# Up projection for all tokens first, then a down projection by Strassen's algorithm with 7 products for 8

## What was changed

The kernel is cut into two phases. In the first, `up` runs for all 16 groups, and the gated `p_t` of each group is stored in DRAM (`p_dram`, 2 MB a group). During groups 1 to 4 B is turned, scaled by 2, combined into seven blocks, split into hi and lo, and stored in DRAM (`w_dram`, 14.7 MB). In the second phase, which reuses the SBUF space of the first, pairs of 128-token tiles are read back (`p32`, 1 MB a pair). VectorE makes four sums of blocks (S1 to S4), ScalarE and VectorE split seven operands, TensorE does seven products of 12 matmuls a pair, and VectorE adds each running sum into the residual in `io`. Three PSUM chains (two banks each) collect the products; a product that continues a chain waits for the earlier addition that reads it. The hardware loop is gone: all is unrolled. Outputs leave as 1 MB stores.

```diff
+    p_dram = nc.dram_tensor("p_dram", [NG, P, MC, G], F32, kind="Internal").ap()
+    w_dram = nc.dram_tensor("w_dram", [PROD, P, 2, HK, BANK], F32, kind="Internal").ap()
...
+            b_w = sb2("b_w", [P, PROD, 2, HK, BANK], F32R)
+            io = sb2("io", [P, IOS, 2, D])
...
+        B11, B21, B22, T1, T3, T2, NT4 = range(PROD)
+        PW = [B11, B21, T2, T1, T3, B22, NT4]
+        A11, A12, S2, S1, S3, S4, A22 = range(PROD)
+        WAT = [4, 5, 6, 0, 1, 2, 3]
+        OUT_OF = [(0, 0), (0, 0), (0, 1), (1, 1), (1, 1), (0, 1), (1, 0)]
+        def chain_of(q, j):
+            chain = [chain_a, chain_b, chain_a, chain_c, chain_a, chain_c, chain_a][j]
+            return chain[:, q % 2, :]
...
+            def load_down_weights(j):
+                at = WAT[j]
+                if j == 0:
+                    sp.wait_ge(h_ps, up_index(NG - 1, 0))
+                    sp.wait_ge(y_ps, DC * NG)
...
+                if at < 4:
+                    sp.wait_ge(h_ps, up_index(NG - 1, 2 * at + 2))
+                sp.dma_start(b_w[:, at, :, :, :].bitcast(F32), w_dram[PW[j], :, :, :, :]).then_inc(w_in[j], 16)
...
+            def load_residual(q):
+                if q == 0:
+                    sp.wait_ge(h_ps, MC * NG)
...
+            for g in range(NG):
...
+                if not ahead:
+                    for j in range(3):
+                        load_down_weights(j)
+                    load_p(0)
+                    load_p(1)
+                for m in range(MC):
...
+                    store_p(g, m)
+                    if not ahead and m % 2 == 1:
+                        load_down_weights(3 + m // 2)
...
+            for q in range(IOS):
+                load_residual(q)
+            for q in range(PAIRS):
+                if q + 2 < PAIRS:
+                    load_p(q + 2)
+                store_out(q)
+                if q + IOS < PAIRS:
+                    load_residual(q + IOS)
...
+            def add(q, j):
...
+                if j == 0:
+                    dve.wait_ge(r_landed[q % IOS], 16 * (q // IOS + 1))
+                dve.wait_ge(m_ps, PROD * q + j + 1)
+                dve.wait_ge(o_done, PROD * q + j)
+                nc.vector.tensor_tensor(io[:, q % IOS, tile, ds], chain_of(q, j), io[:, q % IOS, tile, ds],
+                                        ALU.add).then_inc(o_done, 1)
...
+            for q in range(PAIRS):
+                more = q + 1 < PAIRS
+                add(q, 0)
+                if more:
+                    combine(q + 1, S1)
+                    combine(q + 1, S2)
+                add(q, 1)
+                if more:
+                    operand_lo(q + 1, 0)
+                    operand_lo(q + 1, 1)
+                add(q, 2)
+                if more:
+                    operand_lo(q + 1, 2)
+                    combine(q + 1, S3)
+                add(q, 3)
+                if more:
+                    operand_lo(q + 1, 3)
+                    combine(q + 1, S4)
+                for j in range(4, PROD):
+                    add(q, j)
+                    if more:
+                        operand_lo(q + 1, j)
...
+            def product(q, j):
+                n = PROD * q + j
+                if q == 0:
+                    pe.wait_ge(w_in[j], 16)
+                if j in (0, 1, 3):
+                    if q >= 2:
+                        pe.wait_ge(o_done, PROD * (q - 2) + {0: 7, 1: 2, 3: 6}[j])
...
+                    pe.wait_ge(o_done, PROD * q + {2: 1, 4: 3, 5: 4, 6: 5}[j])
+                pe.wait_ge(op_lod, n + 1)
+                first = j in (0, 1, 3)
+                o, w = op[n % SLOTS], b_w[:, WAT[j], :, :, :]
+                for kt in range(HK):
+                    for i, (a, b) in enumerate(((1, 0), (0, 1), (0, 0))):
+                        last = nc.tensor.matmul(chain_of(q, j), o[:, a, kt, :], w[:, b, kt, :],
+                                                start=(first and kt == 0 and i == 0),
+                                                stop=(kt == HK - 1 and i == 2), skip_group_check=not first)
+                last.then_inc(m_ps, 1)
```

More of the change, by code:

```diff
@@ L36, in conditioned_moe_kernel @@
     KPM = P // R
[L37 to L44, removed]
     JB = 4
     TOP = 8
-    assert K == P // 2 and BPT == 2 and DC == MC == 8 and HALVES == 2 and OUTS % OSLOTS == 0
-    assert UNITS == 16 and PAIRS == 4
+    XPAIRS = DC // 2
+    HK = MC // 2
+    PAIRS = NB * C // (2 * P)
+    PROD = 7
+    SLOTS = 9
+    IOS = 3
+    assert K == P // 2 and BPT == 2 and DC == MC == 8 and TILES == 4 and NG == 16 and PAIRS == 32
@@ new lines, in conditioned_moe_kernel, with sb @@
+        cond_sb = ctx.enter_context(nc.sbuf_tensor("cond_sb", [1, NB], I32))
+        with ExitStack() as up_ctx:
+            def sb(name, shape, dt=F32):
+                return up_ctx.enter_context(nc.sbuf_tensor(name, shape, dt))
+            a_w = sb("a_w", [P, MC, 2, DC, P], F32R)
+            y0 = sb("y0", [P, 2, DC, G], F32R)
+            x_in = sb("x_in", [P, XPAIRS, TILES, 2 * P])
+            with nc.sbuf_tensor("a_stage", [P, MC, D], F32) as a_stage, \
+                    nc.sbuf_tensor("wr_stage", [P, D], F32) as wr_stage:
+                pass
+            y1 = sb("y1", [P, 2, DC, G], F32R)
+            p_t = sb("p_t", [P, MC, G])
+            b_stage = sb("b_stage", [P, KPM, P])
+            b_order = sb("b_order", [P, DC, KPM, R])
+            b32 = sb("b32", [P, 2, D])
+            bo = [sb(f"bo{i}", [P, 2, BANK], F32R) for i in range(2)]
+            wr_t = sb("wr_t", [P, DC, P], F32R)
+            w_diag = sb("w_diag", [P, 2, TILES, P])
+            rows = sb("rows", [P, TILES, K])
+            rest1 = sb("rest1", [P, TILES, K])
+            rest2 = sb("rest2", [P, TILES, K])
+            below = sb("below", [P, TILES, K])
+            gates_n = sb("gates_n", [P, TILES, K])
+            sg = sb("sg", [P, BANK])
+            max1 = sb("max1", [P, TILES, TOP])
+            max2 = sb("max2", [P, TILES, TOP])
+            gsum = sb("gsum", [P, TILES])
+            ginv = sb("ginv", [P, TILES])
+            hb = up_ctx.enter_context(nc.psum_tensor("hb", [P, 4, BANK], F32))
+            cb = up_ctx.enter_context(nc.psum_tensor("cb", [P, 2, BANK], F32))
+            sb_bank = up_ctx.enter_context(nc.psum_tensor("sb_bank", [P, BANK], F32))
+            tr_bank = up_ctx.enter_context(nc.psum_tensor("tr_bank", [P, BANK], F32))
@@ L107, in conditioned_moe_kernel @@
         wr_lod = sem("wr_lod")
[L108 to L113, removed]
+        a_landed = [sem(f"a_landed{m}") for m in range(MC)]
+        a_ps = sem("a_ps")
+        a_hid = sem("a_hid")
+        a_lod = sem("a_lod")
+        w_landed = [sem(f"w_landed{i}") for i in range(2)]
+        x_landed = [sem(f"x_landed{i}") for i in range(XPAIRS)]
         y_ps = sem("y_ps")
@@ L141, in conditioned_moe_kernel @@
-        WR_BANKS = DC // JB
+        p_stored = [sem(f"p_stored{m}") for m in range(MC)]
+        b_landed = sem("b_landed")
+        b_ordered = sem("b_ordered")
+        bt_ps = sem("bt_ps")
+        bt_out = sem("bt_out")
+        bt_made = sem("bt_made")
+        bo_hid = sem("bo_hid")
+        bo_lod = sem("bo_lod")
+        bo_stored = [sem(f"bo_stored{i}") for i in range(2)]
+        w_in = [sem(f"w_in{j}") for j in range(PROD)]
+        p_in = [sem(f"p_in{i}") for i in range(2)]
+        s_made = sem("s_made")
@@ L144, in conditioned_moe_kernel @@
+        op_hid = sem("op_hid")
+        op_lod = sem("op_lod")
+        m_ps = sem("m_ps")
+        o_done = sem("o_done")
+        r_landed = [sem(f"r_landed{i}") for i in range(IOS)]
+        stored = [sem(f"stored{i}") for i in range(IOS)]
         MAX1, REST1, MAX2, REST2, BELOW, CHOSEN, WEIGHTED, SUMMED, INVERTED, GATED = range(1, 11)
         STEPS = GATED
[L147 to L154, removed]
+        BPREP = {1: 0, 2: 1, 3: 2, 4: 3}
@@ L218, in steady @@
[L218 to L235, removed]
+                    if g > 0:
+                        sp.wait_ge(p_stored[m], 16 * g)
@@ new lines, in spread_gates, with store_p @@
+                    for half in range(2):
+                        gate_rows = slice(half * K + m * KPM, half * K + (m + 1) * KPM)
+                        src = sg[gate_rows, 0:2 * P].unsqueeze(1).broadcast_to([KPM, R, 2 * P])
+                        sp.dma_start(p_t[:, m, half * 2 * P:(half + 1) * 2 * P], src).then_inc(gx_landed[m], 16)
+            def store_p(g, m):
+                sp.wait_ge(p_done, up_index(g, m) + 1)
+                sp.dma_start(p_dram[g, :, m, :], p_t[:, m, :]).then_inc(p_stored[m], 16)
@@ new lines, in load_p @@
+            def load_p(q):
+                g, half = q // 2, q % 2
+                if q == 0:
+                    for i in range(2):
+                        sp.wait_ge(bo_stored[i], 16 * PROD * HK // 2)
+                if q >= 2:
+                    sp.wait_ge(op_lod, PROD * (q - 1))
+                if half == 0:
+                    for m in range(MC):
+                        sp.wait_ge(p_stored[m], 16 * (g + 1))
```

(280 more changed lines are left out.)

436 lines of the change are left out of this document (206 added, 230 removed).

## The computation

```python
# x (128, 64, 1024), W[condition] (128, 64, 64), A (64, 16, 1024), B (64, 1024, 16), Wr (64, 1024)
y = einsum('bct,bcd->bdt', x, W[condition])          # conditioning
scores = y @ Wr.T                                     # router
G = top-16 of scores, softmax over them, 0 elsewhere  # gates
h = einsum('nd,krd->nkr', y, A)                       # up: 1024 -> 64*16 = 1024
out = x + 2.0 * einsum('nkr,kdr->nd', h * G[:, :, None], B)   # down: 1024 -> 1024
```

## Where the time went without the edit

| what | value |
|---|---|
| time, median of 3 runs | 1612.02 us (1611.97 to 1612.33) |
| profiled execution | span 1610.8 us from the first to the last instruction; no separate time of it is given, and the runs above took 1611.97 to 1612.33 us |
| mean granted clock of TensorE | 1.000 (2.4 GHz) |
| TensorE matmul busy | 1598.2 us, 99% of the span |
| VectorE, ScalarE, GpSimd busy | 478.4 us (30%), 227.6 us (14%), 9.1 us (1%) |
| chain that ended last | TensorE 98%; of the span `down` (L613) 43%, `up` (L597) 43%, conditioning (L545) 7% |
| HBM read, written | 78.12 MB, 33.55 MB; the DMA queues moved 145.52 MB, mean 90 GB/s |

### Its profile

One profiled execution on the slowest core, in us unless ns is written; L12 is line 12 of the kernel. 1 busy time (PEld: TensorE's weight loads), 2 busy tenths in 40 slices (PEclk: granted clock), 3 DMA queues, 4 the chain that ended last, 5 costly groups with the idle time before them and its releaser, 6 DMA issues.

```text
span 1610.8 us, 21317 instructions
## 1 busy us (share of the span) xinstructions
PE 1598.2 (99%) x7656; PEld 1342.4 (83%) x7656; DVE 478.4 (30%) x1187; ACT 227.6 (14%) x467; POOL 9.1 (1%) x14
## 2 busy tenths in 40 slices
PE   7999999999999999999999999999999999999999
PEld 6888888888888888888888888888888888888887
DVE  5541231413323132231422314123141231413212
ACT  4420110201102020110201102011020110201101
POOL 1100000000000000000000000000000000000000
PEclk9999999999999999999999999999999999999999
DMA  9414233141431414224042240423413233141412
GB/s 280 115 54 97 81 100 112 53 95 64 110 102 63 109 41 120 90 71 135 31 105 81 84 127 26 105 81 96 116 45 89 78 106 105 57 102 52 116 42 79
DMA packets 125365, 145.52 MB, mean 90 GB/s; under 512 B 17697, under 2 KB 91426, under 8 KB 125346
## 3 DMA queue, kind: packets, MB, share of 16 engines
q1 hardware_dynamic: 125026, 145.20, 31.5%
q10 hardware_dynamic: 320, 0.07, 0.0%
HBM read 78.12 MB, written 33.55 MB: 69 GB/s over the span
## 4 chain that ended last, share of the span: by engine, by line
PE 98%; DVE 1%; ACTq 0%; ACT 0%; issue 0%; DMA 0%; DVEq 0%
PE ob L613 43%; PE hb L597 43%; PE ob L545 7%; PE sb_bank L555 2%; PE sb_bank L557 2%; PE ob L529 1%; PE tr_bank L577 0%; PE sb_bank L584 0%; ACTq L167 0%; DVE b_lo L373 0%; ACTq L159 0%; DVE a_lo L373 0%; ACT L276 0%; DMA cond_sb<-in_itok_B 0%; DVE rest L432 0%
## 5 line engine op out<-in xcount | busy, mean ns | idle before, releaser
L613 PE MATMUL ob<-b_hi,ps_lo 128*128 128x512 f32 x1024 | 401.8, 392 | 0.0
L597 PE MATMUL hb<-y_hi,a_lo 128*128 128x512 f32 x1024 | 399.0, 390 | 0.0
L613 PE MATMUL ob<-b_hi,ps_hi 128*128 128x512 f32 x1024 | 398.9, 390 | 0.0
L613 PE MATMUL ob<-b_lo,ps_hi 128*128 128x512 f32 x1024 | 398.7, 389 | 0.0
L597 PE MATMUL hb<-y_hi,a_hi 128*128 128x512 f32 x1024 | 398.4, 389 | 0.0
L597 PE MATMUL hb<-y_lo,a_hi 128*128 128x512 f32 x1024 | 398.4, 389 | 0.0
L299 ACT ACTIVATE ps_hi<-p_t 128x256 fp32r<-128x256 f32 x256 | 106.6, 417 | 1032.6 <-DVE p_t L384 657.9
L384 DVE TENSOR_TENSOR p_t<-hb,p_t 128x512 f32<-128x512 f32 x128 | 88.5, 691 | 534.8 <-PE hb L597 531.1
L613 PEld LDWEIGHTS ob<-b_hi,ps_hi 128*128 128x128 f32 x1024 | 192.2, 188 | 40.8
L597 PEld LDWEIGHTS hb<-y_hi,a_lo 128*128 128x128 f32 x1024 | 192.2, 188 | 40.0 <-issue 0.2
L597 PEld LDWEIGHTS hb<-y_hi,a_hi 128*128 128x128 f32 x1024 | 192.2, 188 | 40.0
(11 more groups left out here) (44 smaller groups left out, 305.8 us busy)
## 6 DMA issues: line engine op xcount, KB each, us to landing
x_in<-in_x SPq DMA_DIRECT2D x64, 512.0 KB, 5.1
p_t<-sg SPq DMA_DIRECT2D x256, 128.0 KB
io<-in_x SPq DMA_DIRECT2D x128, 256.0 KB, 3.7
out<-io SPq DMA_DIRECT2D x128, 256.0 KB, 2.1
a_stage<-in_L_ffn_A SPq DMA_DIRECT2D x8, 512.0 KB, 9.6
b_stage<-in_L_ffn_B SPq DMA_DIRECT2D x8, 512.0 KB, 8.9
w_diag<-in_L_cond_weights SPq DMA_DIRECT2D x124, 16.0 KB, 1.9
wr_stage<-in_L_ffn_Wr SPq DMA_DIRECT2D x2, 256.0 KB, 4.0
```

Source lines behind the costliest of these rows:

```text
L597: last = nc.tensor.matmul(hb[:, m % 2, :], w[:, c, ms], y[:, c, :], start=(c == 0 and i == 0), stop=(c == DC - 1 and i == 2))
L613: last = nc.tensor.matmul(ob[:, k % OSLOTS, :], p[:, slot, i, :], b[:, m, ds], start=(m == 0 and j == 0), stop=(m == MC - 1 and j == 2))
```

## Timing with the edit

Change in run time: +7.7%.

The changed kernel takes 1735.74 us (median, 1734.72 to 1737.22), the kernel before 1612.17 us: a ratio of 1.077 (95% interval 1.075 to 1.078), slower by 124 us. The profiled execution has a span of 1734.6 us at a mean granted clock of 0.945.

A forecast was written before the change was run, and what follows sets the result against it. TensorE, busy without a gap at 2.4 GHz from 304 to 1504 us, was taken as the bound. 1612 - 87 (384 matmuls) + 14 (seam 10, end 3, start 1) = 1539 us; predicted 1540 us, range 1528 to 1560.

The forecast's parts named there:

- the price of the up phase: Up phase: up, conditioning and router keep their matmuls; what comes in is mostly off the path; start +1 us.
- What comes in is mostly off the path: Added VectorE, ScalarE and DMA work, worked out per down-phase pair of 19.1 us, mostly does not lengthen TensorE's path.
- VectorE 12.4 us forecast: Down phase, per pair: 18 VectorE operations of 512 columns at about 0.69 us, within the pair's 19.1 us.
- DMA 165 GB/s forecast: Down phase: DMA moves 3 MB a pair, about 165 GB/s, where 367 GB/s were reached before.
- the seam: Between the phases: some 20 MB land around group 15, then the first residual; TensorE waits 8 to 12 us, say +10.
- The start changes little: +1 us: Start of the kernel: little changes, +1 us in the sum.
- The seven products for eight: Down projection: 2688 matmuls instead of 3072; the 384 that go lie on the path at 0.227 us, -87 us.
- The way to a slower kernel: Down phase: ordered additions, sums, splits and handovers stretch products from 2.72 to 3.1 us; 1626 us with seam; slower 0.04.
- the longer end: End of the kernel: the last store is 1 MB instead of 0.25 MB, +3 us on 3.5 us idle before.

## Afterwards

### Why the prediction was wrong

The forecast was 1540 us; the kernel took 1735.7 us, slower by 124 us instead of faster by 72.

**The main cause: loads behind 16 gate spreads in SyncE's list of issues.** The changed kernel turns B in groups 1 to 4, and TensorE's program has the first turn one chain into the group. The load for it stands in SyncE's program order behind 16 gate spreads (DMAs that copy each row of gates 16 times; 1.4 us of issue each, 23 us) and the reads and loads of eight mixing matrices (11.6 us). TensorE waited 43.2 us once and about 38 us three times, 156.3 us in all, and lost 9.4 us more behind these waits, since the granted clock had fallen while it stood (0.50 from 218.7 to 230.2 us in the second of them; four turns took 1.11 us behind the wait, 0.60 one chain later). With only the B loads issued ahead, same queue and same bytes, the kernel took 1605.8 us, 130 us less; with only the first of each group's two loads moved up, by 11.6 us, it took 39.7 us less. With the B loads ahead and the 28 weight stores issued by ScalarE besides, whose lateness on SyncE had held 27.8 us of the rest, it took 1580.0 us, 0.980 of the kernel before. So two moves of issues gave back 156 of the 196 us by which the forecast missed.

**The step that failed: the price of the up phase.** "What comes in is mostly off the path", the prediction says, and it works that out for a pair of the down phase only. There it was right: VectorE 12.4 us forecast for a pair of 19.1 us and 11.5 measured (242.5 us busy in 400), DMA 165 GB/s forecast and 164 measured. The preparation of B in groups 1 to 4 has no term in the sum; for all that comes ahead of the seam there is "The start changes little: +1 us". The runs showed some 166 us in its place in groups 1 to 4 alone. What the prediction never priced is SyncE's issue time, which was in the trace of the kernel before:

```profile
615.57 11.47 SPq L216 DMA_DIRECT2D p_t<-sg  x8
```

Eight spreads took 11.47 us there, the same 1.4 us each. But there a group lasts 99 us and the next group's gates have half of it. In the up phase a group lasts about 55 us (192 x 0.227 + 8 x 1.35 us of mixing and routing), SyncE's issues of it come to some 42 us (spreads 23, number reads 6.4, mixing loads 5.2, the rest p and x), and the turn of B asked for its load 5 us into the group.

The Trainium skill, "DMA: Bandwidth & Descriptors", section "Issuing engines are not separate DMA queues", says that initiating DMAs on several engines saves only the sequencer's time, "which is usually small relative to the DMA itself". Here that time was not small for the spreads: eight of them held SyncE from 1056.25 to 1068.91 us while the share of the DMA engines was 0.47; and with the 28 stores issued by ScalarE the kernel took 25.8 us less. The Trainium skill, "Perfetto Trace Analysis", section 'What "DMA-bound" means', names a solid track of the DMA sequencer as a bound of its own; this trace agrees, with SyncE issuing from 202.8 to 247.6 us, but for 6.3 us of number reads, while the DMA engines' share was 0.44.

**The seven products for eight: right.** -87 us was forecast for 384 matmuls fewer. Behind the seam TensorE is without a gap in the down phase and a pair takes 19.04 us, 84 matmuls of 0.227 us (stores at 1158.93 and 1177.97 us). The way to a slower kernel that the prediction named, ordered additions that stretch a product to 3.1 us, did not happen: products follow at 2.72 us. The kernel is slower for another reason.

**The seam: mechanism right, size short.** About 10 us was forecast for the wait between the phases; TensorE waited 24.4 us and lost 3.5 us more at half clock (two products of 4.1 and 4.5 us from start to start instead of 2.72, and one that lasted 3.2 us instead of 2.9). The sum let the transfer of weights, p and first residual begin with group 15 at 1048 us and last 57 us. It began at 1069 us, behind the spreads, and lasted 53.6 us, until the residual landed at 1122.7 us; from 1070 to 1120 us the engines moved 342 to 434 GB/s. So the length held and the start was 21 us late. But with the first loads issued 13 us earlier alone nothing was gained: the spreads behind them then took 18.3 us to issue, the engines fell to 109 GB/s from 1080 to 1090 us, and the last four weight loads left at 1090 us and later, as before. With three weight loads ahead of the spreads, the p loads later and the residual ahead of the last weight load, the wait fell by 7.5 us. So this is bytes and issue order together, and the split between them stays open.

**The ledger.** In spans, 1734.6 - 1610.8 = +123.8 us: -87.0 matmuls, +156.3 waits for B, +9.4 half clock behind them, +24.4 seam and +3.5 its half clock, +7.5 waits for A's turns in the start and about +3 half clock there, +2.6 waits for scores, +1.9 the longer end (5.2 us behind the last matmul instead of 3.3, where +3 was forecast). The sum is +121.6; some 2 us stay open. The start was given +1 us and cost about 10: A is turned through two PSUM banks instead of four, and TensorE waits for their splits. That the banks are the reason is read from the program and was not tried in a run.

### What to carry to other kernels

An issuing engine's list is a resource with a time of its own: add up its issues for each stage by rows, as for any engine, before work is moved into a shorter stage, and ask of each load what stands ahead of it. A load that a program needs early in a stage belongs at the end of the stage before, or on another engine's queue. When one wait in such a list is taken away, look for the next one that hangs on the same list: here the end of 156 us of waits for B gave 130 us, and the stores on another engine's list gave 26 more.

### What the runs showed of the hardware

- A gate spread (source rows of SBUF repeated 16 times, 128 KB) holds SyncE 1.4 us at each issue, where a 1 MB store in the down phase holds it 0.38 us. The time of an issue does not follow the bytes.
- With the DMA engines at a share of 0.9 to 1.0, single issues became long: a p load held SyncE 0.53 us in the median and 9.5 us at the seam, and with the first loads of the down phase issued 13 us earlier a gate spread took 1.45 us in the median and 7.0 us at most. In SyncE's timelines what stood behind such an issue left only after it.
- The DMA engines moved 434 GB/s from 1100 to 1110 us, in 2 MB weight loads from DRAM for the most part, above the 367 GB/s that the kernel before had shown.
